# A two-layer graph network on one core: 16-byte slot records written right behind the lookups, and one index per slot row in layer 1

## The chip, the core and the metric

One core of one Trainium2 chip runs the whole kernel. The metric is the device time of one execution in microseconds (us). Before the change three timed runs gave 3145.16, 3144.66 and 3142.26 us, a median of 3144.66 us. A separate execution was taken with the hardware profiler on; all rows below come from it.

## The reference

100000 nodes with 64 features each, 25000 edges (source, destination, type 0 to 49), sorted by destination. The first part adds to each node the sum of its neighbours, runs two linear layers, a batch normalisation over all nodes and a layer normalisation. The second part is three relational layers: per destination and edge type the mean of the source rows times a matrix of that type, plus the node times a root matrix plus a bias.

```python
neigh = segment_sum(h[src], dst, num_segments=N_NODES)
x = relu(((1 + eps) * h + neigh) @ W1 + b1) @ W2 + b2
x = x1 = layernorm(h + h + relu(batchnorm(x) * gamma + beta))
...
def rgcn(x):                       # three times, relu between
    s = segment_sum(x[src], dst * R + etype) / max(count, 1)
    return einsum('nrd,rde->ne', s, w_rel) + x @ w_root + bias
out = layernorm(x1 + rgcn(rgcn(rgcn(x1))))
```

A node that is the destination of no edge gets only the root part of each layer, so those nodes go through a dense path with no sums.

## The kernel before, in words

Work is cut into tiles of 128 partitions by 8 rows of 64 numbers (128x512). There are GE = 25 groups of edges (1024 each), GD = 98 groups of nodes, and GS = 28 groups of slots. A slot is one place in a list of the edges ordered by type, in which each type begins at a new tile of 64, so that one matrix serves a whole tile; an edge knows its slot as `addr_i`. Each engine runs its own list of instructions, written by hand, and they meet at semaphores.

The stages, with the engine that does what:

1. **Opening.** DVE works out slots and indices. SP loads weights, writes zeros over the scratch in DRAM (L1128 to L1131: the slot rows are 28 blocks of 272 KB), loads the first x groups, and stores the relation matrices. GpSimd (POOL) issues an indirect DMA for every 128 rows it fetches or scatters. It starts with x at the destinations (200 DMAs, L1383) and goes on with x at the sources (200, same line). They pass through 8 buffers, which SP stores (L1146).
2. **Statistics.** 148 steps over PE, ACT and DVE give the batch moments (L1736, L1514, L1520, L705). From step 45 on, DVE also adds up the neighbours (`neighbours`, L708), one group per three steps, from the rows that POOL fetched. It also builds a table from node to edge.
3. **Lookups.** POOL reads that table for every source, 128 at a time (`look_up`, L1388, 200 DMAs). The answer, 0 or the edge whose row belongs to that node, goes into `rec`, four numbers per edge.
4. **Edge stage.** For each group `edge(g)` (L877) makes the normalised rows of the destinations and of the sources. The destination rows are stored in edge order (`store_edge`, L1193). The source rows go into one of 4 `wide` buffers with the record beside each row (68 numbers, L887 and L889; the record's copy waits for all lookups). POOL scatters them to their slots in DRAM (`to_slots`, L1395, 200 DMAs).
5. **Turn-over.** One dense group of 84 partitions runs. When all scatters have landed, SP reads the slot rows back with their records (L1221, four loads of 1904 KB), DVE copies out the records and makes the indices `lidx` and `row_i` (L930 to L935). Out of the records' keys come the counts per mean, in a chain over PE, SP and DVE (L937 to L969).
6. **Three layers.** Per slot group POOL fetches rows, PE turns and multiplies them (L1869, L1885), DVE scales (L989), SP stores messages. Then per edge group POOL gathers messages (L1458) and DVE sums them. In layer 1 SP loads the slot's own rows (L1237) and POOL then fetches over them, by `lidx`, only those whose source is a destination (L1440; other indices are out of bounds and are skipped). In layers 2 and 3 POOL fetches every row by `row_i` (L1447). The 94 dense node groups that are left are interleaved, one per step. A step is two slot groups or two edge groups; in layer 3's slot part it is one.
7. **Output.** POOL scatters the last rows (L1472, 200 DMAs).

SP, POOL and DVE take their instructions in order, so what stands behind a waiting instruction waits too. POOL has a ring of 4 buffers for slots: the fetch for group n waits until PE has turned group n-4.

Of the kernel before, what the change touches and what calls it, by code (L numbers as in the profile page):

```python
# [26 lines left out]
I32 = mybir.dt.int32  # L27
F16 = mybir.dt.float16
ALU = mybir.AluOpType
# [23 lines left out]
WD = D + REC  # L53
# [37 lines left out]
LEAD = GE  # L91
QUART = TS // 4
# [60 lines left out]
def build(nc, x, src, dst, etype, W1, b1, W2, b2, gamma, beta, eps, w0_rel, w0_root, b0, w1_rel,  # L153
          w1_root, c1, w2_rel, w2_root, c2, out):
    ctx = ExitStack()
    with ctx:
# [12 lines left out]
        rows_of = [None] + [dram(f"rows{l}", (EP + NS, D)) for l in (1, 2)]  # L169
        dst_rows = [dram("dst_rows0", (EP, D))] + [rows_of[l][0:EP, :] for l in (1, 2)]  # L170
        node_hid = dram("node_hid", (GD * P, W))
        dst_hid = dram("dst_hid", (GE * P, W))
        padded_slots = dram("slot_rows0", (NS + PADS, WD))
        slot_rows = [padded_slots[0:NS, :]] + [rows_of[l][EP:EP + NS, :] for l in (1, 2)]
# [22 lines left out]
        zeros = sb("zeros", [P, T * WD])  # L197
# [83 lines left out]
        wide_flat = [sb(f"wide{h}", [P, T * WD]) for h in range(RING)]  # L281
        wide = [w[:, :].rearrange("p (t w) -> p t w", w=WD) for w in wide_flat]
# [7 lines left out]
        slot_rec = sb("slot_rec", [P, TS, 3])  # L290
        qidx = sb("qidx", [P, TS], I32)
        lidx = sb("lidx", [P, TS], I32)
        own_row = sb("own_row", [P, TS])
        row_i = sb("row_i", [P, TS], I32)
# [13 lines left out]
        rec_in = [agg[:, h * QUART * WD:(h + 1) * QUART * WD] for h in (0, 1, 2, 0)]  # L308
# [19 lines left out]
        def slot_view(l, g):  # L328
            return slot_rows[l].rearrange("(p t) w -> p t w", p=P)[:, g * T:(g + 1) * T, 0:D]

        def slot_tile(b):
            return wide_flat[b][:, 0:W].rearrange("p (t d) -> p t d", d=D)

        def record_view(g):
            return slot_rows[0].rearrange("(p t) w -> p (t w)", p=P)[:, bass.ds(g * T * WD, T * WD)]

# [32 lines left out]
        for u in range(U):  # L369
            plan[f"loaded{u}"] = [("early", 32 * uses("early", u)), ("edge", 16 * uses("edge", u) * (1 + is_dst(u))), ("dense", 32 * uses("dense", u)),  # L370
                                  ("mix", 32 * uses("mix", u))]
            plan[f"stored{u}"] = [("early", 16 * uses("early", u)), ("edge", 16 * uses("edge", u) * is_dst(u)), ("dense", 16 * uses("dense", u))]
# [45 lines left out]
        wide_ready = sem("wide_filled")  # L418
        scaled = sem("rows_scaled")
        scales = [0]  # L420
        wide_out = [sem(f"wide_scattered{h}") for h in range(RING)]
        s_rin = [sem(f"records_loaded{h}") for h in range(4)]
        s_key = sem("keys_moved")
        s_std = sem("y_std")
        slot_loaded = [sem(f"slot_loaded{h}") for h in range(RING)]
# [54 lines left out]
        def _(dve):  # L480
# [241 lines left out]
            def table():  # L722
                n = BLOCKS
                cums, marks = [wide_flat[h][0:n, 0:W] for h in range(2)], [wide_flat[2 + h][0:n, 0:W] for h in range(2)]
# [141 lines left out]
            def sum_x(stage, i, us):  # L866

                for u, p in us:
                    if stage in FIRST:
                        dve.wait_ge(S["v2_ready"], free("v2_ready", stage, i, u))  # L870
                    elif is_dst(u):
                        dve.wait_ge(S[f"stored{u}"], at(f"stored{u}", stage, 16 * (i + 1)))
# [4 lines left out]
            def edge(g):  # L877
                d, s, b = 2 * g, 2 * g + 1, g % RING
# [33 lines left out]
            dve.wait_ge(tab_out, 16 * 2)  # L912
            for g in range(GE):
                edge(g)
            for u in (0, 2):
                dve.wait_ge(S[f"stored{u}"], at(f"stored{u}", "edge", 16 + 16 * uses("edge", u)))
# [6 lines left out]
            for h in range(4):  # L923
                dve.wait_ge(s_rin[h], 16)
                ins = dve.tensor_copy(slot_rec[:, h * QUART:(h + 1) * QUART, :],
                                      rec_in[h].rearrange("p (t w) -> p t w", w=WD)[:, :, D:D + 3])
                if h == 0:
                    step(ins, "quarter_read")
            step(ins, "rec_ready")
            for out_i, k in ((qidx, 0), (lidx, 1)):  # L930

                step(ts(inv[:, :], slot_rec[:, :, k], 0.0, float(BIG), ALU.is_equal, ALU.mult))
                step(stt(out_i[:, :], slot_rec[:, :, k], -1.0, inv[:, :], ALU.add, ALU.add), "indices_ready")
            step(stt(inv[:, :], slot_rec[:, :, 1], 0.0, own_row[:, :], ALU.is_equal, ALU.mult))
            step(stt(row_i[:, :], slot_rec[:, :, 1], -1.0, inv[:, :], ALU.add, ALU.add), "rows_known")  # L935
# [142 lines left out]
        def _(sp):  # L1078
# [51 lines left out]
            with sp.Fori(0, GS) as g:  # L1130
                sp.dma_start(record_view(g), zeros[:, 0:T * WD]).then_inc(s_zero, 16)  # L1131
# [83 lines left out]
            for b in range(RING):  # L1215
                sp.wait_ge(wide_out[b], 16 * T * per_buffer(GE, RING, b))
            sv = slot_rows[0].rearrange("(p t) w -> p (t w)", p=P)
            for h in range(4):
# [761 lines left out]
```

## Time and profile before

| | |
|---|---|
| median of three timed runs | 3144.66 us |
| profiled execution, its span (its own time is given by nothing else) | 4131.7 us |
| busy time: POOL, DVE, PE, ACT | 2262.4, 1889.9, 1787.5, 695.3 us |
| indirect DMAs that POOL issues | 2276 |
| chain that ended last: "another core or an unknown queue" | 31% |
| the same: DVE, PE, "issue" | 18%, 18%, 17% |

The profiled execution takes 987 us longer than the timed runs. Busy time is the time in which an engine executes an instruction; for POOL that is the making of an indirect DMA, and not its data's way. "Remote" and "unknown queue" are waits whose end the profile can't put down to any recorded instruction.

### The profile page before, as it was taken

The numbers are of one execution on the slowest core, as the hardware profiler recorded it, in microseconds if no ns is written. First come the engines' busy times: TensorE is split into PE (matmuls) and PEld (weight loads), VectorE is DVE, ScalarE is ACT, GpSimd is POOL, SyncE is SP. The second block draws the span as 40 slices with busy tenths as digits, with TensorE's granted clock in tenths as the row PEclk, the third lists the DMA queues.
The fourth block names the chain that finished last, engine by engine and source line by source line (L and its number), as shares of the span: only waits on it lengthen the run. The fifth ranks groups of instructions, "written<-read, shape, count | busy, mean of one in ns | idle before, by whom it ended". The sixth has DMA issues, their size and how long they took to land.

```text
span 4131.7 us, 31938 instructions
## 1 busy us (share of the span) xinstructions
PE 1787.5 (43%) x7446; PEld 1192.1 (29%) x7551; DVE 1889.9 (46%) x6823; ACT 695.3 (17%) x1433; POOL 2262.4 (55%) x2316
## 2 busy tenths in 40 slices
PE   0156766322854441454434345543445667244000
PEld 0022323100433331343323234432334445133000
DVE  8433444110665553233445524444654667365532
ACT  0012222100411110122211112221112223011000
POOL 7755444775015554655556366655645553655576
PEclk9778887655976665777767767776766788577555
DMA  6355656211633335544422234542323444221110
GB/s 174 90 142 164 181 168 182 78 27 30 205 107 111 111 104 178 136 137 116 120 61 71 64 97 137 150 114 60 83 66 102 125 126 121 46 51 47 55 44 25
DMA packets 373593, 434.33 MB, mean 105 GB/s; under 512 B 114806, under 2 KB 215677, under 8 KB 372765
## 3 DMA queue, kind: packets, MB, share of 16 engines
q1 hardware_dynamic: 253792, 285.63, 23.6%
q0 software_dynamic: 72960, 61.83, 7.6%
q10 hardware_dynamic: 46652, 84.82, 6.5%
q8 instruction: 62, 1.02, 0.1%
q14 instruction: 127, 1.03, 0.1%
HBM read 284.70 MB, written 198.23 MB: 117 GB/s over the span
## 4 chain that ended last, share of the span: by engine, by line
another core or an unknown queue 31%; DVE 18%; PE 18%; issue 17%; ACT 7%; POOL 7%; DMA 1%; ACTq 1%; POOLq 0%; SPq 0%; DVEq 0%
POOL out_dram L1472 5%; DVE st L833 3%; PE bank L1736 3%; PE bank L1720 3%; PE bank L1885 3%; DVE vr L1005 3%; PE bank L1729 2%; ACT aT L1514 2%; PE bank L1798 2%; PE bank L1740 1%; DVE vr L858 1%; DVE vr L874 1%; PE bank L1712 1%; POOL gath L1458 1%
## 5 line engine op out<-in xcount | busy, mean ns | idle before, releaser
L1458 POOL DMA_INDIRECT gath<-msg_rows,addr_i x600 | 582.4, 971 | 445.5 <-issue 248.9
L1447 POOL DMA_INDIRECT wide<-rows,row_i x448 | 436.5, 974 | 280.4 <-issue 127.1
L1399 POOL DMA_INDIRECT slot_rows<-wide,addr_i x200 | 197.4, 987 | 369.0 <-DVE wide L889 312.5
L705 DVE BATCH_NORM_STATS2 ybn<-bank 128x6 f32<-128x512 f32 x148 | 103.2, 697 | 582.7 <-remote 296.8
L1440 POOL DMA_INDIRECT wide<-dst_rows,lidx x224 | 227.0, 1014 | 188.3 <-DMA wide<-slot_rows 93.3
L1736 PE MATMUL bank<-xT,w 128*128 128x512 f32 (+1 forms) x296 | 198.3, 758 | 286.0 <-issue 174.1
L1798 PE MATMUL bank<-aT,root 128*128 128x512 f32 x196 | 143.4, 823 | 405.8 <-ACT aT L1620 314.2
L1472 POOL DMA_INDIRECT out_dram<-vr,last_i x200 | 206.4, 1032 | 114.0 <-issue 60.7
L1712 PE MATMUL bank<-ident,vr 128*128 128x128 f32 (+1 forms) x392 | 84.5, 354 | 400.2 <-DVE vr L861 319.0
L1729 PE MATMUL bank<-aT,w 128*128 128x512 f32 (+1 forms) x296 | 182.7, 703 | 171.5 <-ACT aT L1514 95.7
L874 DVE SCALAR_TENSOR_TENSOR vr<-bank,xr 128x512 f32<-128x512 f32 x148 | 101.8, 688 | 285.7 <-remote 201.8
L1492 ACT ACTIVATE lns<-lns,const 128x8 f32<-128x8 f32 (+1 forms) x267 | 79.5, 298 | 898.7 <-DVE lns L844 704.7
L1391 POOL DMA_INDIRECT rec<-node_table,srci x200 | 193.2, 966 | 65.3 <-issue 65.3
L989 DVE TENSOR_TENSOR ring_d<-bank,inv 128x256 f32<-128x256 f32 x168 | 68.2, 421 | 342.5 <-remote 212.1
L1005 DVE SCALAR_TENSOR_TENSOR vr<-vr,keep,gath 128x64 f32<-128x64 f32 x597 | 169.9, 285 | 77.3 <-DVE vr L1005 31.6
L1885 PE MATMUL bank<-rel_w,aT 128*128 128x128 f32 (+1 forms) x672 | 170.6, 346 | 73.6 <-ACT xT L1586 63.4
L833 DVE BATCH_NORM_STATS2 st<-vr 128x6 f32<-128x64 f32 x1384 | 191.9, 213 | 5.2
L1712 PEld LDWEIGHTS bank<-ident,vr 128*128 128x128 f32 (+1 forms) x392 | 56.6, 178 | 421.8 <-DVE vr L861 336.9
L1620 ACT ACTIVATE aT<-bank,rootb 128x512 f32<-128x512 f32 x94 | 64.6, 687 | 653.5 <-remote 424.8
L1383 POOL DMA_INDIRECT gath<-in_x_dram,srci x104 | 101.0, 971 | 134.3 <-DVE agg L717 87.3
L1885 PEld LDWEIGHTS bank<-rel_w,aT 128*128 128x128 f32 x672 | 153.2, 260 | 65.5 <-ACT xT L1586 55.1
L1736 PEld LDWEIGHTS bank<-xT,w 128*128 128x128 f32 x296 | 57.3, 222 | 396.4 <-issue 231.9
(289 smaller groups left out, 4638.5 us busy)
## 6 DMA issues: line engine op xcount, KB each, us to landing
tile_w<-rel_all SPq DMA_DIRECT2D x448, 96.0 KB
rel_w<-tile_w SPq DMA_DIRECT2D x168, 256.0 KB
xr<-in_x_dram SPq DMA_DIRECT2D x101, 256.0 KB
node_hid<-aT ACTq DMA_DIRECT2D x97, 256.0 KB
xr<-node_hid SPq DMA_DIRECT2D x94, 256.0 KB
out_dram<-orow SPq DMA_DIRECT2D x94, 256.0 KB
msg_rows<-ring_d SPq DMA_DIRECT2D x84, 256.0 KB
rows<-ring_s ACTq DMA_DIRECT2D x56, 256.0 KB
```

The lines of the kernel that those rows point to most:

```text
L833: ins = dve.bn_stats(stats_[0:p, u * T + j, :], buf[u][0:p, j * D:(j + 1) * D])
L1005: ins = stt(sums[:, row], prev, keep[:, g * T + t:g * T + t + 1], rows[:, row], ALU.mult, ALU.add)
L1391: pool.indirect_dma_start(out=rec[:, t, 1:2], out_offset=None, in_=node_table[:, :], in_offset=bass.IndirectOffsetOnAxis(ap=srci[:, t:t + ...
L1399: pool.indirect_dma_start(out=padded_slots[:, :], out_offset=bass.IndirectOffsetOnAxis(ap=addr_i[:, g * T + k:g * T + k + 1], axis=0), in_ ...
L1440: pool.indirect_dma_start(out=wide_flat[b][:, k * D:(k + 1) * D], out_offset=None, in_=dst_rows[0][:, :], in_offset=bass.IndirectOffsetOnA ...
L1447: pool.indirect_dma_start(out=wide_flat[b][:, k * D:(k + 1) * D], out_offset=None, in_=rows_of[l][:, :], in_offset=bass.IndirectOffsetOnAx ...
L1458: pool.indirect_dma_start(out=gath[b][:, k * D:(k + 1) * D], out_offset=None, in_=padded_msgs[:, :], in_offset=bass.IndirectOffsetOnAxis(a ...
L1472: pool.indirect_dma_start(out=out[:, :], out_offset=bass.IndirectOffsetOnAxis(ap=last_i[:, g * T + k:g * T + k + 1], axis=0), in_=vr[u][:, ...
L1729: mm(bank[2 * u][:, 0:w], w2[:, :], aT[u][:, 0:w], start=True, stop=True).then_inc(st_y, 1)
L1736: mm(bank[2 * u + 1][:, 0:w], w1[:, :], xT[u][:, 0:w], start=True, stop=True).then_inc(st_hid, 1)
L1798: mm(bank[2 * u + 1][:, 0:4 * p], root[1][:, :], aT[u][:, 0:4 * p], start=True, stop=True).then_inc(S["r1_ready"], 1)
L1885: ins = mm(bank[6 + h][:, (k % HT) * 2 * D:(k % HT) * 2 * D + wide_to], slots_t[n % 2][k % 2][:, (k // 2) * P:(k // 2 + 1) * P], w_ring[n ...
```

## The change

The record of an edge no longer travels with its source row. POOL scatters the 16-byte records alone, straight behind the lookups, into a small DRAM table, and loads that table back itself with one DMA. DVE makes the indices in the middle of the edge stage, ahead of pair 20 of 25. The source rows are stored in edge order by SP, behind the destination rows in one tensor `rows0`, and in layer 1 POOL fetches every slot row from there by one index `first_i`, with no bounds. The zeros over the slot rows shrink from 28 blocks of 272 KB to two of 224 KB.

```diff
-        wide_flat = [sb(f"wide{h}", [P, T * WD]) for h in range(RING)]
+        wide = [sb(f"wide{h}", [P, W]) for h in range(RING)]
...
             def edge(g):
...
-                if g >= RING:
-                    dve.wait_ge(wide_out[b], 16 * T * nth_use(g - RING, RING))
-                norm_rows("edge", *at_s, vr, st, lns, lnb, LN1, wide[b][:, :, 0:D])
-                dve.wait_ge(looked, 16 * TE)
-                dve.tensor_copy(wide[b][:, :, D:WD], rec[:, g * T:(g + 1) * T, :]).then_inc(wide_ready, 1)
+                norm_rows("edge", *at_s, vr, st, lns, lnb, LN1)
+
+            def slot_indices():
+                dve.wait_ge(s_rin, 16)
+                e1, pos = slot_rec[:, :, 0], slot_rec[:, :, 1]
+                step(stt(inv[:, :], pos, 0.0, own_row[:, :], ALU.is_equal, ALU.mult))
+                step(stt(row_i[:, :], pos, -1.0, inv[:, :], ALU.add, ALU.add))
...
+                step(stt(first_i[:, :], pos, -1.0, inv[:, :], ALU.add, ALU.add), "indices_ready")
...
             for g in range(GE):
+                if g == INDEX_STEP:
+                    slot_indices()
                 edge(g)
...
-            with sp.Fori(0, GS) as g:
-                sp.dma_start(record_view(g), zeros[:, 0:T * WD]).then_inc(s_zero, 16)
+            for h in range(2):
+                sp.dma_start(record_view()[:, h * HALF * REC:(h + 1) * HALF * REC], zeros[:, :]).then_inc(s_zero, 16)
...
             def store_edge(g):
-                u = 2 * g % U
-                sp.wait_ge(S["x1_ready"], at("x1_ready", "edge", 2 * g + 1))
-                sp.dma_start(edge_rows(dst_rows[0], g), vr[u][:, :]).then_inc(S[f"stored{u}"], 16)
+                for n, rows in ((2 * g, dst_rows[0]), (2 * g + 1, src_rows)):
+                    u = n % U
+                    sp.wait_ge(S["x1_ready"], at("x1_ready", "edge", n + 1))
+                    sp.dma_start(edge_rows(rows, g), vr[u][:, :]).then_inc(S[f"stored{u}"], 16)
...
-            for h in range(4):
-                if h == 3:
-                    sp.wait_ge(s_dve, DV["quarter_read"])
-                sp.dma_start(rec_in[h], sv[:, h * QUART * WD:(h + 1) * QUART * WD]).then_inc(s_rin[h], 16)
...
             pool.wait_ge(tab_out, 16 * 2)
-            for g in range(LEAD):
+            for g in range(GE):
                 look_up(g)
-            pool.wait_ge(s_zero, 16 * (2 + GS))
+            pool.wait_ge(looked, 16 * TE)
+            pool.wait_ge(s_dve, DV["sorted"])
+            pool.wait_ge(s_zero, 16 * 4)
             for g in range(GE):
                 to_slots(g)
...
+            pool.wait_ge(rec_out, 16 * TE)
+            pool.dma_start(slot_rec[:, :, :].rearrange("p t w -> p (t w)"), record_view()).then_inc(s_rin, 16)
             pool.wait_ge(s_dve, DV["indices_ready"])
...
-            pe.wait_ge(s_dve, DV["rec_ready"])
+            pe.wait_ge(s_rin, 16)
+            pe.wait_ge(S["v2_ready"], at("v2_ready", "dense", U + DENSE_ONLY))
```

**POOL behind the lookups, before** (`rec<-node_table` is a lookup, `slot_rows<-wide` a scatter of eight for one pair; the pair of rows with a wait and x7 repeats 25 times):

```order
L1391 DMA rec<-node_table,srci 128x1 [waits table_stored]
L1391 DMA rec<-node_table,srci 128x1 x199
L1399 DMA slot_rows<-wide,addr_i 29272x68 [waits wide_filled,scratch_zeroed]
L1399 DMA slot_rows<-wide,addr_i 29272x68 x7
L1399 DMA slot_rows<-wide,addr_i 29272x68 [waits wide_filled]
```

**And in the change:**

```order
L1367 DMA rec<-node_table,srci 128x1 [waits table_stored]
L1367 DMA rec<-node_table,srci 128x1 x199
L1373 DMA slot_records<-rec,addr_i 29272x4 [waits scratch_zeroed,vector_step,table_read]
L1373 DMA slot_records<-rec,addr_i 29272x4 x199
L1387 DMA slot_rec<-slot_records 128x896 [waits records_scattered]
L1413 DMA wide<-rows,first_i 128x64 [waits stored2,stored1,stored3,stored0,vector_step]
L1413 DMA wide<-rows,first_i 128x64 x31
L1413 DMA wide<-rows,first_i 128x64 [waits slots_turned]
```

The scatters lost their wait on DVE's rows, and layer 1's first fetch now waits for all four row buffers' stores and for the indices.

**DVE in the edge stage of the change, between pairs 19 and 20** (`slot_indices`, then the first operation of pair 20; line numbers are those of the changed file):

```order
L851 TENSOR_TENSOR vr<-vr,lnb 128x512 [waits rows_scaled]
L880 SCALAR_TENSOR_TENSOR inv<-slot_rec,own_row 128x224 [waits records_loaded]
L881 SCALAR_TENSOR_TENSOR row_i<-slot_rec,inv 128x224 [waits vector_step]
L883 TENSOR_SCALAR inv<-slot_rec 128x224 [waits vector_step]
L884 SCALAR_TENSOR_TENSOR tmps<-own_row,inv 128x224 [waits vector_step]
L885 SCALAR_TENSOR_TENSOR inv<-slot_rec,tmps 128x224 [waits vector_step]
L886 SCALAR_TENSOR_TENSOR inv<-slot_rec,inv 128x224 [waits vector_step]
L887 SCALAR_TENSOR_TENSOR first_i<-slot_rec,inv 128x224 [waits vector_step]
L864 SCALAR_TENSOR_TENSOR vr<-bank,xr 128x512 [waits y_ready,stored0,vector_step]
```

These seven operations are new at this place; the first waits for the record table, and pairs 20 to 24 stand behind it.

## Rows read from the trace of the kernel before

**Rows 1.** Page: span; busy time and share of the engines
```profile
span 4131.7 us, 31938 instructions
...
PE 1787.5 (43%) x7446; PEld 1192.1 (29%) x7551; DVE 1889.9 (46%) x6823; ACT 695.3 (17%) x1433; POOL 2262.4 (55%) x2316
```

**Rows 2.** Lines, POOL: count, busy us, mean ns, idle before, what ended it
```profile
L1458 POOL DMA_INDIRECT gath<-msg_rows,addr_i x600 | 582.4, 971 | 445.5 <-issue 248.9 <-DVE vr L1005 170.1 <-DMA msg_rows<-ring_d 26.5
L1447 POOL DMA_INDIRECT wide<-rows,row_i x448 | 436.5, 974 | 280.4 <-issue 127.1 <-PE bank L1869 95.9 <-remote 54.4
L1440 POOL DMA_INDIRECT wide<-dst_rows,lidx x224 | 227.0, 1014 | 188.3 <-DMA wide<-slot_rows 93.3 <-issue 68.7 <-DVE row_i L935 26.2
L1472 POOL DMA_INDIRECT out_dram<-vr,last_i x200 | 206.4, 1032 | 114.0 <-issue 60.7 <-DVE vr L861 53.3
L1399 POOL DMA_INDIRECT slot_rows<-wide,addr_i x200 | 197.4, 987 | 369.0 <-DVE wide L889 312.5 <-issue 56.6
L1391 POOL DMA_INDIRECT rec<-node_table,srci x200 | 193.2, 966 | 65.3 <-issue 65.3
L1383 POOL DMA_INDIRECT gath<-in_x_dram,dclamp x104 | 108.5, 1043 | 65.6 <-issue 30.2 <-DMA dst_x<-gath 29.3 <-DVE tmpf L605 6.1
```

**Rows 3.** Timeline during the lookups: start, length, engine, line, idle before
```profile
751.25 0.94 POOL L1391 DMA_INDIRECT rec<-node_table,srci  x1 [0.31 <-issue]
...
761.27 0.60 ACT L1520 ACTIVATE xT<-bank 128x512 f32<-128x512 f32 x1 [8.42 <-remote]
...
767.67 0.70 DVE L705 BATCH_NORM_STATS2 ybn<-bank 128x6 f32<-128x512 f32 x1 [19.18 <-remote]
```

**Rows 4.** Windows of L705, one per step of the statistics: length, busy (count)
```profile
1040.00:1150.00 110.00, 26.43 (x38) 0.98 0.68 203
745.00:1010.00 265.00, 8.20 (x12) 0.52 0.13 33
```

**Rows 5.** Three lines asked for alone: min/median/max ns, first and last start
```profile
L1391 POOL DMA_INDIRECT rec<-node_table,srci x200: 940/944/1471, 746.3 to 1003.3; - x100
...
L705 DVE BATCH_NORM_STATS2 ybn<-bank x148: 515/699/701, 178.1 to 1150.2; 128x6 f32<-128x512 f32 x147, 128x6 f32<-128x336 f32 x1
...
L889 DVE COPY wide<-rec x25: 172/174/176, 1211.5 to 1560.6; 128x32 f32<-128x32 f32 x25
```

**Rows 6.** Timeline of DVE, ends of three successive pairs of the edge stage
```profile
1249.29 0.17 DVE L889 COPY wide<-rec 128x32 f32<-128x32 f32 x1
...
1268.84 0.17 DVE L889 COPY wide<-rec 128x32 f32<-128x32 f32 x1
...
1279.38 0.17 DVE L889 COPY wide<-rec 128x32 f32<-128x32 f32 x1
```

**Rows 7.** Timeline of the opening, SP's queue and POOL
```profile
43.69 4.30 SPq L1131 DMA_DIRECT2D slot_rows<-zeros  x6
...
70.88 0.65 SPq L1153 DMA_DIRECT2D rel_all<-rel_w  x1
...
122.77 0.94 POOL L1383 DMA_INDIRECT gath<-in_x_dram,dclamp  x1 [5.61 <-DMA dst_x<-gath]
```

**Rows 8.** Page, DMA issues: count, KB each, us to landing
```profile
agg<-slot_rows SPq DMA_DIRECT2D x4, 1904.0 KB, 10.3
```

**Rows 9.** Timeline from the last pair to layer 1's first turn
```profile
1560.74 0.58 SPq L1140 DMA_DIRECT2D aT<-node_hid  x1
...
1569.91 0.96 POOL L1399 DMA_INDIRECT slot_rows<-wide,addr_i  x1 [0.30 <-issue]
...
1583.53 0.69 DVE L861 TENSOR_TENSOR orow<-orow,lnb 84x512 f32<-84x512 f32 x1
...
1595.98 0.45 DVE L934 SCALAR_TENSOR_TENSOR inv<-slot_rec,own_row 128x224 f32<-128x224 f32 x1
...
1596.96 0.42 DVE L937 COPY agg<-bank 112x256 f32<-112x256 f32 x1
...
1597.10 1.04 POOL L1440 DMA_INDIRECT wide<-dst_rows,lidx  x1 [26.23 <-DVE row_i L935]
...
1605.91 1.01 SPq L1227 DMA_DIRECT2D key_line<-agg  x1
...
1633.89 0.16 DVE L959 COPY runc<-bank 112x4 f32<-112x4 f32 x1 [13.27 <-remote]
...
1642.94 1.08 PE L1869 MATMUL bank<-ident,wide 128*128 128x128 f32 x4 [4.92 <-DVE xT L977]
```

More of the change, by code:

```diff
@@ L168, in build @@
         dst_x = dram("dst_x", (EP, D))
-        rows_of = [None] + [dram(f"rows{l}", (EP + NS, D)) for l in (1, 2)]
-        dst_rows = [dram("dst_rows0", (EP, D))] + [rows_of[l][0:EP, :] for l in (1, 2)]
+        rows_of = [dram("rows0", (2 * EP, D))] + [dram(f"rows{l}", (EP + NS, D)) for l in (1, 2)]
+        dst_rows = [rows_of[l][0:EP, :] for l in range(L)]
+        src_rows = rows_of[0][EP:2 * EP, :]
         node_hid = dram("node_hid", (GD * P, W))
         dst_hid = dram("dst_hid", (GE * P, W))
-        padded_slots = dram("slot_rows0", (NS + PADS, WD))
-        slot_rows = [padded_slots[0:NS, :]] + [rows_of[l][EP:EP + NS, :] for l in (1, 2)]
+        slot_records = dram("slot_records", (NS + PADS, REC))
         padded_msgs = dram("msg_rows", (NS + PADS, D))
@@ L196, in build @@
         edge1 = sb("edge1", [P, TE])
-        zeros = sb("zeros", [P, T * WD])
+        zeros = sb("zeros", [P, HALF * REC])
         const = sb("const", [P, 2])
@@ L371, in build @@
                                   ("mix", 32 * uses("mix", u))]
-            plan[f"stored{u}"] = [("early", 16 * uses("early", u)), ("edge", 16 * uses("edge", u) * is_dst(u)), ("dense", 16 * uses("dense", u))]
+            plan[f"stored{u}"] = [("early", 16 * uses("early", u)), ("edge", 16 * uses("edge", u)), ("dense", 16 * uses("dense", u))]
             plan[f"x1_loaded{u}"] = [("fin", 16 * per_buffer(GE, U, u))]
@@ L417, in build @@
         src_turned, src_copied, src_hid, src_relu = (sem("src_" + k) for k in ("turned", "copied", "hidden", "relu"))
-        wide_ready = sem("wide_filled")
         scaled = sem("rows_scaled")
         scales = [0]
-        wide_out = [sem(f"wide_scattered{h}") for h in range(RING)]
-        s_rin = [sem(f"records_loaded{h}") for h in range(4)]
+        rec_out, s_rin = sem("records_scattered"), sem("records_loaded")
         s_key = sem("keys_moved")
         s_std = sem("y_std")
-        slot_loaded = [sem(f"slot_loaded{h}") for h in range(RING)]
         weights_in = [sem(f"tile_weights_loaded{h}") for h in range(RING)]
@@ L723, in table @@
                 n = BLOCKS
-                cums, marks = [wide_flat[h][0:n, 0:W] for h in range(2)], [wide_flat[2 + h][0:n, 0:W] for h in range(2)]
+                cums, marks = [wide[h][0:n, 0:W] for h in range(2)], [wide[2 + h][0:n, 0:W] for h in range(2)]
                 dve.wait_ge(hot_used, TE)
@@ L910, in _ @@
             rounds(dve, EARLY, U, lambda i, us: dense("early", i, us))
-            dve.wait_ge(tab_out, 16 * 2)
             for g in range(GE):
+                if g == INDEX_STEP:
+                    slot_indices()
                 edge(g)
-            for u in (0, 2):
+            for u in range(U):
                 dve.wait_ge(S[f"stored{u}"], at(f"stored{u}", "edge", 16 + 16 * uses("edge", u)))
@@ L921, in _ @@
             dense("dense", *dense_rounds[0])
-            for h in range(4):
[L924 to L935, printed above, removed]
             dve.wait_ge(s_pe, 7)
@@ L1436, in _ @@
                     b = n % RING
[L1437 to L1444 removed]
+                    index = row_i if l else first_i
+                    if n >= RING:
                         pool.wait_ge(s_turned, n - RING + 1)
[L1446 to L1449 removed]
+                    for k in range(T):
+                        pool.indirect_dma_start(
+                            out=wide[b][:, k * D:(k + 1) * D], out_offset=None, in_=rows_of[l][:, :],
+                            in_offset=bass.IndirectOffsetOnAxis(ap=index[:, j * T + k:j * T + k + 1], axis=0)).then_inc(fetched[b], 16)
                 for h in range(2):
@@ L1756, in _ @@
             pe.wait_ge(s_dve, DV["table_counted"])
-            done(mm(bank[6][0:BLOCKS, 0:1], before[0:BLOCKS, 0:BLOCKS], wide_flat[1][0:BLOCKS, W - 1:W], start=True, stop=True))
+            done(mm(bank[6][0:BLOCKS, 0:1], before[0:BLOCKS, 0:BLOCKS], wide[1][0:BLOCKS, W - 1:W], start=True, stop=True))
             for k in range(TABLE_STEP, FREE_STEPS):
```

70 lines of the change are left out of this document (20 added, 50 removed).

## The prediction

> **What bounds the kernel now.** I begin with the page. The profiled span is 987 us longer than the median of the timed runs, and the busiest engine, POOL, shows 2262 us of work [rows 1]. So I ask first which of the waits in this trace can also be in a timed run.
>
> POOL's lines [rows 2] show what its work is: 2276 indirect DMAs at 0.97 to 1.04 us each. Behind each one comes a gap that the profile calls "issue"; for the 200 lookups it is 65.3 us, 0.3 us apiece, and nothing precedes it. The lookups run without any other wait and take 258 us from first to last, 1.29 us each [rows 5]. Adding 0.3 us for each of 2276 gaps, 683 us, to the 2262 us of work gives 2945 us. A timed run has 3144.66 us, so all of POOL's waits together have about 200 us there. The waits in [rows 2] that follow from a chain of landings (26.2 and 53.3 on DVE, 26.5 on stored messages) take 106 of them. The waits on DVE's and PE's pace, 312.5 and 170.1 on DVE's rows, 93.3 on the slot loads, 95.9 and 54.4 on PE, come to 726 us and can't fit. **In the timed runs POOL issues nearly all the time, and the other engines keep up with it.**
>
> The trace shows where the other engines lose time in the recorded execution. During the lookups POOL goes on at its pace, while ACT and DVE sit 8.4 and 19.2 us in waits that end at nothing recorded [rows 3]. Twelve steps of the statistics take 265 us there, 22 us each; later, with POOL silent, 38 take 110 us, 2.9 us each [rows 4]. I read the first as an effect of recording, as 200 us of slack can't hold it.
> The Trainium skill, "NOTIFIC — the notification-queue block", section "Overflow: three behaviours, one of which stalls the engine", says the block that collects such records holds the producers back inside rather than lose a record; no run here shows its stall counter. By it the sum for the timed runs (below, 25 us slower) stands against a faster profiled execution, as in the first rival; without it the rival's 55 us faster would hold for both.
>
> **Where the change's order is decided.** Call TL the moment when the last lookup has been issued. In the profile the first pair of the edge stage is done at 1211.5, 207 us after TL (1003.3 + 0.9) [rows 5]. Without the recorded waits it is ready much earlier. Behind the last gather, which is issued just ahead of the lookups, DVE has 33 steps left (three behind the last neighbour group, then 30): 33 x 2.9 = 96 us [rows 4]. From the last statistic (1150.2) to the first pair (1211.5) it takes 61 us more [rows 5], with POOL silent. That makes 157 us, while POOL's lookups take 258. So a timed run has the first pair ready about 100 us before TL. In the kernel before, that pair's record copy then waits for the lookups; in the changed kernel it doesn't, and the pairs run on alone.
>
> **The sum, part by part,** counted from TL on POOL's clock.
>
> *Before.* The scatters start at about TL + 2. A pair takes 10.54 us where it runs clean (1268.84 to 1279.38) and 19.6 where it doesn't [rows 6]; POOL's eight scatters take 8 x 1.29 = 10.3. So the last scatter starts 24 x 10.54 + 7 x 1.29 = 262 us later, at TL + 264. From it to layer 1's first fetch the rows give 27.2 us (1569.91 to 1597.10): slot rows landing, 7.6 MB read back, indices [rows 9]. First fetch: **TL + 291**.
>
> *After.* The lookups must land (2), 200 scatters take 258, their landing 2. POOL then loads the record table, 448 KB. Bounds: nothing, and the 10.3 us that each 1904 KB block took to land [rows 8]; I take 5 with the issue, as the table is a quarter of such a block. Table in place: TL + 267. DVE reached pair 20 long before: first pair at TL - 100, 20 more at 10.54, TL + 111 at the latest. It waits some 155 us there, and with it pairs 20 to 24, the dense group and everything on PE and ACT behind them. Then seven index operations at 0.49 us each (two of them from 1595.98 to 1596.96) [rows 9], 3.4 us, five pairs at 10.54, 53 us, and 3 us for the last store (estimate). First fetch: TL + 326. The wait that goes (27.2 behind the scatters) is replaced by a longer one (66 behind the scatters): **+35 us**. Bounds: -5, if in a timed run the first pair is 40 us behind TL, for the other waits leave no more room; +40, if the table needs 10.
>
> *Opening.* Of 28 blocks of zeros two small ones are left. SP had spent 43.69 to 67 us on them and stored the first relations at 70.88; the ninth group of gathers waited 5.61 us for its buffer [rows 7]. SP's part can move up by 20 us, POOL's by no more than its wait: **-5.6 us**; at worst nothing.
>
> *PE behind the records.* In the changed program SP loads the last dense group behind the last source store and three copies, about 4 us after the last pair (in the rows, 1560.74, at once) [rows 9]. From that load to the last dense operation on DVE it takes 23.5 us (1560.74 to 1584.2), then from the turned keys to the first turn of a slot group 46.0 (1596.96 to 1642.94). In those 46.0, 13.3 are a wait without a source (before 1633.89), and up to 8.5 are SP's queue, full of slot loads until 1605.91, which go [rows 9]; 24 us is the least, and I take 25. First turn: 52.5 us after the last pair. POOL begins 3 us after that pair and fills its ring of four in 32 x 1.28 = 41, so it waits some **+10 us**. Before, the ring took longer (41) than the chain (25 from the first fetch), and POOL had no such wait.
>
> *Layer 1.* All fetches land now; those of layers 2 and 3 do so already, at 974 ns against 1014 with bounds [rows 2]: 224 x 40 ns, **-9 us**. The slot loads go: they stopped POOL for 93.3 us in the profile. Each is issued some four groups ahead of its use, 40 us at POOL's pace, so I keep **-5 us** of it; bounds 0 and -93.
>
> *At nothing.* The scatters cost POOL the same: 966 ns for 4 bytes per row, 987 for 272 [rows 2], -4 us at most. The 25 record copies (0.17 us each [rows 5]) leave DVE's pairs: 4 us that POOL or the wait at pair 20 hides. SP stores 25 more blocks of 256 KB, in a stage in which it waits for DVE; they'd cost 25 x 0.3 us of its queue if it didn't.
>
> Sum: 35 - 5.6 + 10 - 9 - 5 = **+25 us**, 3144.66 + 25 = 3170. The sum stands against the timed median. Against the profiled execution's own 4131.7 the same edits give another result, since DVE is 207 us behind TL there, so the table is in place by pair 6: -55, about 4077. That is the first rival.
>
> **Rivals.**
>
> *The records come in time (faster).* If the waits of [rows 3] are in timed runs too, DVE reaches pair 20 after the table is in place; it needs a first pair at TL + 67 or later. Then the first fetch follows the last pair by 3 us, at 1564 of the profile's time, not 1597.1: -33; with +10 for the ring, -9, -5.6 and some -17 of the slot loads, -55: 3090. For it: the profile shows just that order. Against it: the 200 us of slack, of which 106 are spoken for. Chance 0.30.
>
> *PE sets layer 1's end (slower still).* If a step of two slot groups takes PE, ACT and DVE over 20.6 us, the late first turn isn't caught up. It comes at TL + 323 - 5.6 + 52.5 = 370, against 291 + 25 = 316 before: +54, 3195 less a little. Against it: POOL, not PE, has no room in the timed runs. Chance 0.10.
>
> *The wait is shared.* If the first pair comes some 30 us after TL, the kernel before pays those 30 us ahead of its scatters, and the changed one doesn't: the sum is near -5, no change. Chance 0.10. That the change doesn't do what it says is not among these, as its program shows the new order on POOL and DVE.
>
> **How the numbers follow.** The forecast, records late by over 100 us with POOL setting the pace, has 0.50; 3170, its own range 3140 to 3190. A measurement of this kernel can tell about 0.2%, 6 us. Faster by more: 0.30 from the first rival and 0.03 from the bounds; the same: 0.10 and 0.04; slower: the rest, 0.53. The range reaches down to the first rival's middle and a little below and up to the second's: 3085 to 3195.
>
> **What would show it.** The changed kernel's profile should show the scatters on POOL straight behind the lookups without a wait (about 258 us), the record load landing in under 10 us, and the first fetch right behind the last pair's stores. If recording delays the other engines as before, the first index operation waits for nothing in that profile and its span is shorter than 4131.7, while the timed runs are slower. If the timed runs are faster by 1% or more, the reading of the recorded waits was wrong. If DVE waits at the first index operation in the profile too, it is right even there. A first turn over 45 us behind the first fetch, with POOL waiting on PE, confirms the ring's term; waits on PE beyond the first two rounds speak for the second rival.

## The result, and the profile after

Four timed runs of the changed kernel have a median of 3163.86 us (3161.22 to 3167.33), four of the kernel before 3143.46 us (3138.77 to 3145.16). The ratio is 1.007 with a 95% interval of 1.0057 to 1.0084: the change makes the kernel 20.4 us slower. The forecast was 25 us slower.

This time the profiled execution is not longer: its span is 3165.6 us, next to the timed median. The kernel before was therefore profiled once more (the first experiment below), and that profile has a span of 3145.8 us instead of the 4131.7 of [rows 1]. Where the two kernels are compared below, it is by these two profiles.

First the pages, span and busy time by engine, of the changed kernel and then of the kernel before (second profile):

```profile
span 3165.6 us, 31538 instructions
...
PE 1587.5 (50%) x7446; PEld 1081.7 (34%) x7551; DVE 1885.8 (60%) x6795; ACT 695.0 (22%) x1433; POOL 2293.7 (72%) x2317
```

```profile
span 3145.8 us, 32043 instructions
...
PE 1605.8 (51%) x7551; PEld 1090.4 (35%) x7551; DVE 1890.8 (60%) x6823; ACT 695.2 (22%) x1433; POOL 2309.7 (73%) x2316
```

Then POOL's lines of the changed kernel (count, busy us, mean ns, idle time before them and what ended it), which answer to [rows 2]:

```profile
L1424 POOL DMA_INDIRECT gath<-msg_rows,addr_i x600 | 598.5, 998 | 219.9 <-issue 209.0 <-DMA msg_rows<-ring_d 10.9
L1413 POOL DMA_INDIRECT wide<-rows,row_i x448 | 449.0, 1002 | 138.7 <-issue 135.9 <-DMA rows<-opened,open_pos 2.8
L1413 POOL DMA_INDIRECT wide<-rows,first_i x224 | 220.4, 984 | 133.4 <-issue 67.4 <-DMA rows<-vr 58.9 <-PE bank L1836 7.2
...
L1367 POOL DMA_INDIRECT rec<-node_table,srci x200 | 200.7, 1004 | 65.5 <-issue 65.5
L1373 POOL DMA_INDIRECT slot_records<-rec,addr_i x200 | 196.2, 981 | 66.6 <-issue 63.3 <-DMA rec<-node_table,srci 3.3
```

And the same lines of the kernel before, from its second profile:

```profile
L1458 POOL DMA_INDIRECT gath<-msg_rows,addr_i x600 | 597.1, 995 | 218.6 <-issue 207.7 <-DMA msg_rows<-ring_d 10.9
L1447 POOL DMA_INDIRECT wide<-rows,row_i x448 | 449.0, 1002 | 138.7 <-issue 135.9 <-DMA rows<-opened,open_pos 2.8
L1440 POOL DMA_INDIRECT wide<-dst_rows,lidx x224 | 230.7, 1030 | 104.0 <-issue 67.3 <-DVE row_i L935 25.5 <-DMA wide<-slot_rows 11.2
...
L1399 POOL DMA_INDIRECT slot_rows<-wide,addr_i x200 | 205.9, 1029 | 63.1 <-issue 60.7 <-DVE wide L889 2.4
L1391 POOL DMA_INDIRECT rec<-node_table,srci x200 | 198.3, 992 | 63.9 <-issue 63.9
L1383 POOL DMA_INDIRECT gath<-in_x_dram,dclamp x104 | 108.9, 1047 | 40.6 <-issue 31.1 <-DVE tmpf L605 6.1 <-DMA dst_x<-gath 3.4
```

The reader sees two things. In both kernels POOL hardly waits for the other engines: the 312.5 us on DVE ahead of the scatters [rows 2] are 2.4 us here, the 170.1 ahead of the gathers are gone. And the one long wait is new: 58.9 us ahead of layer 1's first fetch, on the stores of the edge stage's rows, where the kernel before waited 25.5 us.

The timeline of the changed kernel says why (start, length, engine, line, idle before; [rows 9] show the same place of before):

```profile
811.32 1.30 POOL L1367 DMA_INDIRECT rec<-node_table,srci  x1 [0.30 <-issue]
...
937.96 0.69 DVE L851 TENSOR_TENSOR vr<-vr,lnb 128x512 f32<-128x512 f32 x1
...
1074.39 0.96 POOL L1373 DMA_INDIRECT slot_records<-rec,addr_i  x1 [0.30 <-issue]
1076.77 0.60 POOL L1387 DMA_DIRECT2D slot_rec<-slot_records  x1 [1.42 <-DMA slot_records<-rec,addr_i]
1080.31 0.55 DVE L880 SCALAR_TENSOR_TENSOR inv<-slot_rec,own_row 128x224 f32<-128x224 f32 x1 [141.66 <-DMA slot_rec<-slot_records]
...
1083.46 0.55 DVE L887 SCALAR_TENSOR_TENSOR first_i<-slot_rec,inv 128x224 int32<-128x224 f32 x1
1084.04 0.69 DVE L864 SCALAR_TENSOR_TENSOR vr<-bank,xr 128x512 f32<-128x512 f32 x1
...
1132.69 0.69 DVE L851 TENSOR_TENSOR vr<-vr,lnb 128x512 f32<-128x512 f32 x1
1136.27 1.00 POOL L1413 DMA_INDIRECT wide<-rows,first_i  x1 [58.89 <-DMA rows<-vr]
...
1182.64 1.09 PE L1836 MATMUL bank<-ident,wide 128*128 128x128 f32 x4 [3.52 <-DVE xT L964]
```

DVE has done the twentieth pair at 938.65 and stands 141.66 us at the first index operation. The record table lands at 1080.31, then come seven index operations (3.7 us), five pairs (1084.04 to 1133.38, 49.3 us) and the last store (2.9 us). POOL issues nothing meanwhile.

Line by line, POOL's account of the 19.8 us between the two spans is:

| POOL's line | us, after minus before |
|---|---|
| wait ahead of layer 1's first fetch (58.9 against 25.5) | +33.4 |
| ring, wait on PE's first turns (7.2 against none) | +7.2 |
| record table: its issue 0.6, the wait ahead of it 1.4, and 3.3 against 2.4 ahead of the scatters | +2.9 |
| waits on slot loads (none against 11.2) | -11.2 |
| layer 1's fetches, busy (220.4 against 230.7) | -10.3 |
| scatters, busy (196.2 against 205.9) and their gaps (63.3 against 60.7) | -7.1 |
| lookups, busy (200.7 against 198.3) and their gaps (65.5 against 63.9) | +4.0 |
| wait for the ninth buffer in the opening (none against 3.4) | -3.4 |
| gathers of messages, busy and idle (818.4 against 815.7) | +2.7 |
| sum | +18.2 |

The rest, 1.6 us, is spread over the other lines. Each side is one profile, and the timed runs of one kernel spread over some 6 us, so the small rows say where time went in these two executions and no more.

### The profile page after: what moved, and what is told of

Read it like the earlier page. It is cut to its first block and busy times, and to the rows that moved or that the text cites. A ratio compares the mean times of both kernels' runs of the same rounds, so it can differ in the third digit from the quotient of the medians.

```text
span 3165.6 us, 31538 instructions
## 1 busy us (share of the span) xinstructions
PE 1587.5 (50%) x7446; PEld 1081.7 (34%) x7551; DVE 1885.8 (60%) x6795; ACT 695.0 (22%) x1433; POOL 2293.7 (72%) x2317
## 5 line engine op out<-in xcount | busy, mean ns | idle before, releaser
L1424 POOL DMA_INDIRECT gath<-msg_rows,addr_i x600 | 598.5, 998 | 219.9 <-issue 209.0
L1413 POOL DMA_INDIRECT wide<-rows,first_i x224 | 220.4, 984 | 133.4 <-issue 67.4
L1438 POOL DMA_INDIRECT out_dram<-vr,last_i x200 | 206.5, 1033 | 86.6 <-issue 60.7
L1367 POOL DMA_INDIRECT rec<-node_table,srci x200 | 200.7, 1004 | 65.5 <-issue 65.5
L1373 POOL DMA_INDIRECT slot_records<-rec,addr_i x200 | 196.2, 981 | 66.6 <-issue 63.3
L1695 PE MATMUL bank<-aT,w 128*128 128x512 f32 (+1 forms) x296 | 162.6, 632 | 25.7 <-ACT aT L1480 24.9
L1702 PE MATMUL bank<-xT,w 128*128 128x512 f32 (+1 forms) x296 | 161.7, 628 | 2.1 <-ACT xT L1486 2.1
L1836 PE MATMUL bank<-ident,wide 128*128 128x128 f32 x336 | 63.7, 322 | 190.9 <-DMA wide<-rows,row_i 131.2
L1852 PE MATMUL bank<-rel_w,aT 128*128 128x128 f32 (+1 forms) x672 | 146.9, 304 | 22.7 <-ACT xT L1552 20.1
L1789 PE MATMUL bank<-xT,w 128*128 128x512 f32 x50 | 43.0, 955 | 218.3 <-ACT xT L1533 218.3
L1764 PE MATMUL bank<-aT,root 128*128 128x512 f32 x196 | 127.3, 738 | 38.7 <-ACT aT L1586 38.1
L1852 PE MATMUL bank<-rel_w,xT 128*128 128x128 f32 (+1 forms) x672 | 144.2, 300 | 0.0
L1684 PE MATMUL bank<-bias,pick 128*128 128x512 bf16 (+1 forms) x236 | 114.8, 486 | 57.2 <-DMA xr<-in_x_dram 21.1
```

The source lines that it names most:

```text
L1367: pool.indirect_dma_start(out=rec[:, t, 1:2], out_offset=None, in_=node_table[:, :], in_offset=bass.IndirectOffsetOnAxis(ap=srci[:, t:t + ...
L1373: pool.indirect_dma_start(out=slot_records[:, :], out_offset=bass.IndirectOffsetOnAxis(ap=addr_i[:, t:t + 1], axis=0), in_=rec[:, t, :], i ...
L1413: pool.indirect_dma_start(out=wide[b][:, k * D:(k + 1) * D], out_offset=None, in_=rows_of[l][:, :], in_offset=bass.IndirectOffsetOnAxis(ap ...
L1424: pool.indirect_dma_start(out=gath[b][:, k * D:(k + 1) * D], out_offset=None, in_=padded_msgs[:, :], in_offset=bass.IndirectOffsetOnAxis(a ...
L1438: pool.indirect_dma_start(out=out[:, :], out_offset=bass.IndirectOffsetOnAxis(ap=last_i[:, g * T + k:g * T + k + 1], axis=0), in_=vr[u][:, ...
L1695: mm(bank[2 * u][:, 0:w], w2[:, :], aT[u][:, 0:w], start=True, stop=True).then_inc(st_y, 1)
```

## Experiments

The theory: a timed run's time is POOL's issuing, and the change costs what stands behind the record table in DVE's list. Its main rival: the source rows' way over DRAM and the full fetches cost it, and DVE's wait lies beside other work. Each median stands beside runs of the kernel before on the same chip (3142.0 to 3143.13 us). "The late kernel" is the changed kernel with the index operations moved, the second experiment.

**The kernel before, profiled once more** (no edit).

> The kernel before, once more with a profile. The theory (POOL issues nearly all the time in a timed run, the rest keeps up): if the profiled span is near 3144 this time, the first pair of the edge stage is ready about 100 us before the last lookup and waits for it, the scatters on POOL wait under 20 us for DVE's rows, the first layer-1 fetch starts about 291 us behind the last lookup, and POOL's waits of all kinds sum to about 200 us. The rival (the waits on DVE's rows, 312 us in the first profile, are in timed runs too): scatters wait 100 us or more. If the span is near 4130 again, it tells nothing new.

Span 3145.8 us, one time 3147.64. The timeline of that profile:

```profile
740.97 0.69 DVE L861 TENSOR_TENSOR wide<-vr,lnb 128x512 f32<-128x512 f32 x1
811.42 0.95 POOL L1391 DMA_INDIRECT rec<-node_table,srci  x1 [0.30 <-issue]
813.71 0.18 DVE L889 COPY wide<-rec 128x32 f32<-128x32 f32 x1 [72.06 <-DMA rec<-node_table,srci]
814.74 1.00 POOL L1399 DMA_INDIRECT slot_rows<-wide,addr_i  x1 [2.37 <-DVE wide L889]
...
1080.37 0.96 POOL L1399 DMA_INDIRECT slot_rows<-wide,addr_i  x1 [0.31 <-issue]
1106.78 1.04 POOL L1440 DMA_INDIRECT wide<-dst_rows,lidx  x1 [25.45 <-DVE row_i L935]
```

The first pair is ready at 741.66, 71 us ahead of TL (812.37), and waits 72.06 us for the lookups. The scatters wait 2.4 us, the first fetch comes at TL + 294.4. The theory is right but for two sizes: the 100 us are 71, and the some 200 us of POOL's waits are about 150 (3145.8 less 2309.7 of work and 683 of gaps). The rival that counted the waits of [rows 2] as real is out.

**The late kernel: index operations behind the last dense group.**

```diff
-                if g == INDEX_STEP:
-                    slot_indices()
                 edge(g)
...
             dense("dense", *dense_rounds[0])
+            slot_indices()
             dve.wait_ge(s_pe, 7)
```

> The changed kernel with the index operations moved behind the 25th pair and the last dense group, so that no pair stands behind the record table. The theory (the change costs what stands behind the table: five pairs): the first fetch follows the table by 3.4 us of index operations and under 2 us of hand-over instead of 56, so -52 us, and PE's chain starts at the table, so the ring's wait of 7 us goes too: 3164 - 59 = 3105 us (3097 to 3113), 1.2% under the kernel before. The rival (the change costs through the source rows' way over DRAM and the full fetches of layer 1, and the wait of DVE lies beside other work): 3164, within 6.

3100.16 us (3100.02 to 3104.16), ratio 0.9875 [0.9859, 0.9892]. The rival's 3164 is out. The timeline of its profile:

```profile
1078.79 0.60 POOL L1385 DMA_DIRECT2D slot_rec<-slot_records  x1 [1.43 <-DMA slot_records<-rec,addr_i]
1082.54 0.56 DVE L879 SCALAR_TENSOR_TENSOR inv<-slot_rec,own_row 128x224 f32<-128x224 f32 x1 [69.67 <-DMA slot_rec<-slot_records]
1086.53 0.99 POOL L1411 DMA_INDIRECT wide<-rows,first_i  x1 [7.14 <-DVE first_i L886]
1107.46 1.09 PE L1834 MATMUL bank<-ident,wide 128*128 128x128 f32 x4 [3.52 <-DVE xT L962]
```

DVE still waits, 69.67 us, but nothing of the edge stage stands behind that wait. POOL waits 7.14 us instead of 58.89, PE's first turn comes 21 us behind the first fetch instead of 46, and the ring's wait of 7.2 us is gone. The same change with this one block moved is 1.2% faster than the kernel before, not 0.7% slower.

**Index operations ahead of pair 10.**

```diff
-INDEX_STEP = 20
+INDEX_STEP = 10
```

> The changed kernel with the index operations ahead of pair 10 instead of pair 20. The theory: ten more pairs stand behind the table at 10.5 us each, so the first fetch comes 105 us later and the kernel takes 3164 + 105 = 3269 us (3255 to 3280). The rival (source rows and fetches cost it, the wait is beside other work): 3164, within 6.

3263.17 us (3258.7 to 3263.93), ratio 1.0387 [1.0369, 1.0404]: 99 us over the changed kernel, where 105 were expected. The timeline of its profile:

```profile
1074.16 0.55 DVE L880 SCALAR_TENSOR_TENSOR inv<-slot_rec,own_row 128x224 f32<-128x224 f32 x1 [243.98 <-DMA slot_rec<-slot_records]
...
1235.27 0.99 POOL L1413 DMA_INDIRECT wide<-rows,first_i  x1 [164.22 <-DMA rows<-vr]
```

The first fetch starts at 1235.27, 99.0 us later. The table is in place 6.2 us earlier (1074.16), so ten pairs cost 105.2 us, 10.5 each, as [rows 6] have it. Why the table came earlier is in the last section.

**Slot loads back in layer 1** (on the late kernel).

```diff
+                if l == 0:
+                    if n >= RING:
+                        sp.wait_ge(s_turned, n - RING + 1)
+                    sp.dma_start(wide[n % RING][:, :], rows_of[0].rearrange("(p t) d -> p (t d)", p=P)[:, j * W:(j + 1) * W]).then_inc(slot_loaded[n % RING], 16)
...
+                    if l == 0:
+                        pool.wait_ge(slot_loaded[b], 16 * nth_use(n, RING))
-                    if n >= RING:
+                    elif n >= RING:
                         pool.wait_ge(s_turned, n - RING + 1)
```

> The kernel with the late index operations, and in layer 1 SP again loads 256 KB into each slot buffer ahead of POOL's fetches over it, as in the kernel before (28 loads; what they load is overwritten). It prices the term of the slot loads, put at 5 us with bounds 0 and 93. The theory: 0 to 12 us over the kernel with the late index operations alone. The rival (the 93 us that POOL waited on them in the first profile of before are in timed runs): 60 to 95 us over it.

3102.48 us (3101.14 to 3104.05), 2.3 us over the late kernel, which its spread doesn't tell from nothing. POOL's wait on the loads is 1.7 us in that profile, not 93.3.

**Bounds check back on layer 1's fetches** (on the late kernel).

```diff
+                    bound = {} if l else dict(bounds_check=2 * EP - 1, oob_is_err=False)
...
-                            in_offset=bass.IndirectOffsetOnAxis(ap=index[:, j * T + k:j * T + k + 1], axis=0)).then_inc(fetched[b], 16)
+                            in_offset=bass.IndirectOffsetOnAxis(ap=index[:, j * T + k:j * T + k + 1], axis=0), **bound).then_inc(fetched[b], 16)
```

> The kernel with the late index operations, whose layer-1 fetches get the bounds check that they had before the change (no index is out of bounds). It prices the term of the fetches, put at 9 us. In the clean profiles a fetch with bounds has a median of 997 ns on POOL and one without of 944. The theory: 224 x 53 ns = 12 us over the kernel with the late index operations alone (8 to 15). The rival (the price followed from the skipped rows or from the place, not from the check): 0, within 3.

3112.3 us (3111.95 to 3116.7), ratio 0.9903 [0.9888, 0.9918]. The difference to the late kernel is 12 us by the medians and 8.8 by the ratios (0.0028 of 3142), and the intervals just overlap, so the size is read from the profile. The one line asked for alone (min/median/max ns), in layers 2 and 3 without bounds and in layer 1 with them:

```profile
L1412 POOL DMA_INDIRECT wide<-rows,row_i x448: 940/944/1463, 1668.7 to 2538.0; - x150
...
L1412 POOL DMA_INDIRECT wide<-rows,first_i x224: 992/997/1434, 1087.6 to 1382.4; - x112
```

The check costs 53 ns on POOL by the medians; in the late kernel layer 1's fetches, without it, have 944 too, and their busy time rises from 218.3 to 227.8 us with it. The indices out of bounds make no difference: the kernel before, which has them, shows a least of 992 and a median of 997 ns for its fetches as well.

**Zero stores back in the opening** (on the late kernel).

```diff
+            with sp.Fori(0, GS) as g:
+                sp.dma_start(no_rows.rearrange("(p t) w -> p (t w)", p=P)[:, bass.ds(g * T * (D + REC), T * (D + REC))], zeros[:, :]).then_inc(s_zero, 16)
...
-            pool.wait_ge(s_zero, 16 * 4)
+            pool.wait_ge(s_zero, 16 * (4 + GS))
```

> The kernel with the late index operations, whose opening stores 28 blocks of 272 KB of zeros again (into a DRAM tensor that nothing reads; POOL's scatters wait for them as before). It prices the opening's term, put at 5.6 us. The theory: POOL's wait for its ninth buffer comes back at 3.4 us, as the clean profile of before has it: +2 to +6 us. The rival (the zeros lay beside other work in a timed run): 0, within 2.

3105.21 us (3103.26 to 3107.09), ratio 0.9883 [0.9868, 0.9898]. The difference to the late kernel is 5.1 us by the medians and 2.5 by the ratios (0.0008 of 3142), and the intervals overlap, so the times alone settle nothing. The profile shows the wait for the ninth buffer back with 5.2 us, where the late kernel has none.

**Index operations behind pair 25, ahead of the dense group.**

```diff
-                if g == INDEX_STEP:
-                    slot_indices()
                 edge(g)
+            slot_indices()
```

> The changed kernel with the index operations right behind the 25th pair, ahead of the last dense group. No pair stands behind the table, but the dense group and with it PE's chain do. The theory: the first fetch starts 8 us behind the table, as with the late index operations, the first turn comes 46 to 50 us later as in the changed kernel, and POOL, whose ring is full after 41, waits 3 to 10 us for it: 3100 + 3 to 10 us, 3103 to 3110. The rival (what costs is that the index operations stand in DVE's list ahead of any work at all): 20 us or more over 3100.

3104.4 us (3098.44 to 3107.2), ratio 0.9872 [0.9857, 0.9887], not to be told from the late kernel. The first turn came 38.7 us behind the first fetch (1126.0 against 1087.3), not 46 to 50, and POOL waited 0.3 us in its ring. The ring's term thus seems to need a dense group that is loaded only behind the last pair's stores, as in the changed kernel; here the chain ends just before the ring is full.

**One fused operation per row instead of two over all rows, in each layer normalisation** (on the late kernel). This one tests what the two profiles showed of POOL's price, told in the last section.

```diff
-                    tt(rows, rows, small[0:p, 5, k:k + T].unsqueeze(2).to_broadcast([p, T, D]), ALU.mult).then_inc(scaled, 1)
-                    scales[0] += 1
-                    dve.wait_ge(scaled, scales[0])
-                    tt(rows if dest is None else dest, rows, nb[0:p, k:k + T].unsqueeze(2).to_broadcast([p, T, D]),
-                       ALU.add).then_inc(S[final], 1)
+                    for t in range(T):
+                        ins = ts(rows[:, t, :], rows[:, t, :], small[0:p, 5, k + t:k + t + 1], nb[0:p, k + t:k + t + 1], ALU.mult, ALU.add)
+                    ins.then_inc(S[final], 1)
```

> The kernel with the late index operations, in which each of DVE's layer normalisations multiplies and adds with eight tensor_scalar operations of 128x64 (factor and summand one number per partition) instead of two tensor_tensor operations of 128x512 with both inputs in SBUF. The theory: an indirect DMA on POOL that runs into such a two-input operation ends 0.83 us behind that operation's end, and so lasts up to 0.5 us longer; in the clean profile of the kernel with the late index operations the durations over the least one sum to 120 us, 80 of them behind the two lines that go. With POOL setting the pace: 3100 - 80 = 3020 us (3010 to 3060; less is gained where the small operations hold POOL too). The rivals: the long ones only fall together with these operations, 3100 within 6; or the sixteen small operations make DVE the slower engine, over 3106.

3066.23 us (3063.11 to 3073.29), ratio 0.9766 [0.9752, 0.978]: 34 us gained, not 80. POOL's and DVE's lines of that profile:

```profile
L1418 POOL DMA_INDIRECT gath<-msg_rows,addr_i x600 | 567.7, 946 | 250.6 <-issue 238.7 <-DMA msg_rows<-ring_d 12.0
L1407 POOL DMA_INDIRECT wide<-rows,row_i x448 | 423.7, 946 | 145.5 <-issue 134.2 <-PE bank L1830 8.4 <-DMA rows<-opened,open_pos 2.9
...
L846 DVE TENSOR_SCALAR vr<-vr,lns,lnb 128x64 f32<-128x64 f32 x1384 | 331.0, 336 | 6.2
```

The price fell as expected: the 2276 durations over the least of their line sum to 47.7 us instead of 124.4. But eight operations of 336 ns per normalisation (the sixteen of the expectation are those of a step's two) take 2.7 us where two of 0.69 took 1.4. In layer 3's slot part, where a step has one slot group beside a dense group, DVE has no such room. POOL waits there 8.4 us in its ring and 43.9 instead of 13.5 ahead of the gathers.

**The same, but not in layer 3's slot part.**

```diff
+                tight = stage == "mix" and FIRST_STEP[2] <= r <= FIRST_STEP[2] + GS
...
+                    if not tight:
+                        for t in range(T):
+                            ins = ts(rows[:, t, :], rows[:, t, :], small[0:p, 5, k + t:k + t + 1], nb[0:p, k + t:k + t + 1], ALU.mult, ALU.add)
+                        ins.then_inc(S[final], 1)
+                        continue
```

> The kernel with the late index operations and eight tensor_scalar operations per normalisation, but with the two tensor_tensor operations again in the 28 steps of layer 3's slot part, where DVE has no room. In the run with them everywhere POOL waited 43.9 us ahead of layer 3's gathers instead of 13.5 and 8 us in its ring in that part. The theory (DVE's longer normalisations there took back part of the gain): these 38 us go, and the long fetches of that part come back, 16 us: 3066 - 38 + 16 = 3044 us (3036 to 3052). The rival (the gain was used up elsewhere): 3066 or more.

3043.85 us (3042.67 to 3046.79), ratio 0.9689 [0.9676, 0.9702], where 3044 was expected. It is 3.1% under the kernel before and the fastest of all here.

## What held of the prediction and what missed, step by step

The mechanism held, and so did the direction. That 25 lies so near 20.4 is in part luck. From the two profiles, the first fetch comes 29.2 us later behind TL, TL itself 0.2 later, and the ring, the fetches and the slot loads give +7.2, -10.3 and -11.2: 15.1 of the 19.8 us, where the sum had +35, -5.6, +10, -9 and -5. Misses of either sign cancel, and the other 4.7 us lie in lines that the sum left out.

- **What bounds the kernel.** POOL, in the timed runs. The second profile of before shows it without any inference: POOL's waits on DVE's rows are 2.4 us there. Reading 726 us of recorded waits as foreign to a timed run, from the ledger of POOL's work, was right. What in the recording caused them stays open; the second profile shows only that they don't belong to the program. The changed kernel's recording held nobody back, so its profile shows DVE's wait at the first index operation, which the prediction named as a sign for its reading, and not the faster execution that it allowed for.
- **The wait at the index operations.** Forecast 155 us, measured 141.7. The first pair was not 100 us ahead of TL but 69 (71 in the kernel before), so the wait is shorter; in part this is made up, as the text counts 20 pairs from the first to the twentieth where there are 19, and they took 10.3 us each. It doesn't matter for the sum, since DVE had reached pair 20 long before the table.
- **The path behind the table.** Table in place: forecast TL + 267, measured TL + 267.7 (TL is 812.62 there). First fetch: forecast TL + 326, measured TL + 323.6. The pairs ran at 9.9 us instead of 10.54, the index operations took 3.7 instead of 3.4.
- **Before.** First fetch: forecast TL + 291, measured TL + 294.4. So the step of +35 is +29.2, mis-sized on both sides. The scatters of before took 266 us from first to last start instead of 262: not DVE's pairs, whose last was ready at 1059.79, set their pace, but POOL's own price of 1029 ns and 0.3 of gap.
- **PE behind the records.** First turn 49.3 us behind the last pair, where 52.5 was the estimate; POOL's wait is 7.2 us where it was 10. In the late kernel it goes.
- **Layer 1.** The fetch term, -9, is -10.3 in the profiles, and 9 to 12 as the bounds check alone. The slot loads, -5, are -11.2 in the profiles, 10.85 of it one wait, 53 us behind the first fetch (at 1159.64). The loads alone cost the late kernel 2.3; why they came late in the kernel before wasn't tried.
- **Opening.** -5.6 against 3.4 of wait that went. It doesn't reach the edge stage: the last lookup starts at 811.3 us after and 811.4 before.
- **At nothing: the scatters.** This step failed. The text gave 4 us at most, taken from rows of different bytes, 966 and 987 ns of [rows 2]. They cost 1029 ns before and 981 after, 9.7 us (part of the +29.2 above), and the lookups take some of that back (2.4). The bytes don't make the difference: the shortest scatter takes 954 ns in both kernels, with 272 bytes per row as with 16. What DVE does meanwhile makes it, as the last section shows.

The rival in which the records come in time is refuted by the wait in the profile and by the experiment at pair 10: if the records came in time, moving the wait ten pairs up would have cost little, and it cost 99 us. The shared wait is out too, as the first pair is ready ahead of TL in both kernels. PE does not set layer 1's end either: POOL's wait on it is 7.2 us, 6.88 of it at 1184.00 ahead of one fetch, and 0.3 in the rest of the layer.

## What to carry to other kernels

Before you cost an edit, hold the profiled span against the timed median, and add up the busiest engine's work and gaps: waits for which that sum leaves no room are not in a timed run. An engine with slack can still be made the critical path by one wait placed in the middle of its list, since everything behind it inherits the wait; put such a wait behind the last work that doesn't need it. Here that place alone decided between 0.7% slower and 1.2% faster.

## What the runs showed of the hardware

An indirect DMA's price on POOL depends on what DVE executes. The timeline of the kernel before (second profile):

```profile
838.55 0.96 POOL L1399 DMA_INDIRECT slot_rows<-wide,addr_i  x1 [0.31 <-issue]
838.79 0.69 DVE L858 TENSOR_TENSOR vr<-vr,lns 128x512 f32<-128x512 f32 x1
839.51 0.69 DVE L861 TENSOR_TENSOR vr<-vr,lnb 128x512 f32<-128x512 f32 x1
839.82 1.22 POOL L1399 DMA_INDIRECT slot_rows<-wide,addr_i  x1 [0.30 <-issue]
```

The second scatter starts 0.31 us into L861's operation and ends 0.84 us behind its end, at 841.04 instead of 840.78. Of the 200 scatters, 49 begin inside an operation of L861; they take 1.09 to 1.45 us, and all 49 end 0.82 to 0.84 us behind that operation's end. None of the other 151 takes over 1.0 us. In the whole profile 330 indirect DMAs take over 1.1 us; 137 of them end 0.81 to 0.88 us behind an operation of L861 and 89 behind one of L858. Both inputs of these operations lie in SBUF.

The windows of three kernels in which all the scatters run (length, busy us and counts of PE, PEld, DVE, ACT, POOL, then TensorE's granted clock and the DMA engines' busy time as shares, and GB/s), before, changed, and with the index operations ahead of pair 10:

```profile
815.00:1081.00 266.00, 152.86 (x565) 109.18 (x565) 206.95 (x917) 45.30 (x98) 205.30 (x200) 0.64 0.45 143
```

```profile
816.00:1076.00 260.00, 80.18 (x305) 60.72 (x310) 99.44 (x432) 23.13 (x49) 196.05 (x200) 0.59 0.27 78
```

```profile
813.00:1069.00 256.00, 14.37 (x61) 10.86 (x59) 14.12 (x58) 3.42 (x7) 192.51 (x200) 0.52 0.07 15
```

With DVE busy for 207, 99 and 14 us beside them, 200 scatters take POOL 205, 196 and 193 us. So a DVE that waits makes POOL's work cheaper, and part of the change's loss came back that way. PE, ACT and the DMA engines are idler in those windows too, but they don't make the price: in the late kernel (812 to 1078) DVE is busy for 149 us and the DMA engines for a share of 0.38, and the scatters take 198.3 us; with the small operations everywhere (808 to 1065) it is 176 us and 0.41, and they take 191.7. With single-input operations in place of those of L858 and L861 the gathers' mean falls from 995 to 946 ns. There DVE seems to be held at times: of the 2168 small operations, 310 ns in the median, 255 take over 400, and 216 of these end within 0.03 us behind the end of an indirect DMA.

The Trainium skill, "SBUF — State Buffer", section "Who interferes with whom", says that a DVE instruction with two SBUF inputs contends with a GpSimd instruction that reads SBUF, and that whichever is issued later blocks. The trace agrees for a DMA that begins inside DVE's operation, with up to 0.5 us per DMA and a tail of 0.83 us behind DVE's end. The other order shows no block here: the 184 operations of L858 (128x512) that begin while POOL makes an indirect DMA take 691 ns in the median, as the other 85 do. The same section reports a probe in which a tensor_tensor did not stall a DMA; here tensor_tensor operations lengthen these indirect DMAs, and the measurement decides.
